# Replanning every engine's instruction order with other planning lengths for transposes and plain products

**Profile.** The page is one execution under the profiler, slowest core; times in us unless marked ns, Lnnn a source line. Parts: engine busy times, 40 slices in busy tenths (PEclk is TensorE's granted clock), DMA queues, the critical chain, the costliest instruction groups (busy, mean ns, idle before and its releaser), DMA issues.

```text
span 139.5 us, 3018 instructions; the slowest of 8 cores (138.5 to 139.5 us)
## 1 busy us (share of the span) xinstructions
PE 132.5 (95%) x1072; PEld 129.8 (93%) x1072; DVE 102.5 (73%) x332; ACT 90.8 (65%) x234; POOL 53.7 (38%) x73
## 2 busy tenths in 40 slices
PE   6989999999999999999999999999999999999950
PEld 6879999999999999999999899999999999999930
DVE  0478888699997869587999987384987985612673
ACT  3767799977686789999967833534697475324220
POOL 1000009969542279999324406320110261420241
PEclk9999999999999999999999999999999999999995
DMA  4999500000000510000000000000000000000112
GB/s 127 199 289 276 223 1 5 0 5 0 0 0 5 50 25 0 7 0 0 2 0 5 2 0 0 5 0 0 0 2 5 0 0 5 0 0 0 42 38 75
DMA packets 2991, 4.86 MB, mean 35 GB/s; under 512 B 544, under 2 KB 1312, under 8 KB 2976
## 3 DMA queue, kind: packets, MB, share of 16 engines
q1 hardware_dynamic: 2976, 4.66, 12.4%
HBM read 4.13 MB, written 0.53 MB: 33 GB/s over the span
## 4 chain that ended last, share of the span: by engine, by line
PE 82%; DVE 7%; DMA 4%; ACT 2%; issue 1%; SPq 1%; POOLq 1%; POOL 0%; DVEq 0%
PE bank L666 10%; PE bank L667 10%; PE bank L673 10%; PE bank L650 6%; PE bank L645 6%; PE bank L646 6%; PE bank L640 6%; PE bank L815 5%; DMA At_f<-adjT 4%; PE bank L727 4%; PE bank L762 3%; PE bank L761 3%; PE bank L767 2%; PE bank L803 1%; PE bank L656 1%; PE bank L659 1%
## 5 line engine op out<-in xcount | busy, mean ns | idle before, releaser
L1187 POOL TENSOR_TENSOR rstd<-rstd,neg_half 128x2 f32<-128x2 f32 x16 | 11.2, 699 | 40.0 <-DVE rstd L1092 40.0
L1183 POOL TENSOR_TENSOR t_lo<-hT,t_hi 128x256 fp32r<-128x256 f32 x16 | 11.8, 738 | 31.3 <-ACT t_hi L865 31.3
L666 PE MATMUL bank<-adjT_hi,n_hi 128*128 128x256 f32 x64 | 16.7, 286 | 0.0
L667 PE MATMUL bank<-adjT_lo,n_hi 128*128 128x256 f32 x64 | 16.5, 282 | 0.0
L865 ACT ACTIVATE n_hi<-bank 128x256 fp32r<-128x256 f32 x24 | 9.4, 390 | 8.7 <-PE bank L762 7.8
L673 PE MATMUL bank<-adjT_hi,n_lo 128*128 128x256 f32 x64 | 12.2, 287 | 0.0
L1021 DVE TENSOR_TENSOR n_lo<-bank,n_hi 128x256 fp32r<-128x256 f32 x24 | 10.1, 420 | 2.9 <-ACT n_hi L865 2.6
L666 PEld LDWEIGHTS bank<-adjT_hi,n_hi 128*128 128x128 f32 x64 | 12.1, 189 | 0.1
L667 PEld LDWEIGHTS bank<-adjT_lo,n_hi 128*128 128x128 f32 x64 | 12.2, 190 | 0.0
L645 PE MATMUL bank<-m_hi,w_hi 128*128 128x256 f32 x40 | 11.6, 293 | 0.0
L1021 DVE TENSOR_TENSOR q_lo<-bank,q_hi 128x256 fp32r<-128x256 f32 x24 | 10.1, 419 | 2.0 <-ACT q_hi L865 1.3
(11 more groups left out here) (155 smaller groups left out, 481.0 us busy)
## 6 DMA issues: line engine op xcount, KB each, us to landing
At_f<-adjT SPq DMA_DIRECT2D x4, 256.0 KB, 6.3
A_f<-adj SPq DMA_DIRECT2D x1, 1024.0 KB, 10.9
late_raw<-late_w SPq DMA_DIRECT2D x1, 576.0 KB, 11.5
x_in<-x SPq DMA_DIRECT2D x2, 256.0 KB, 4.8
out<-x_nat SPq DMA_DIRECT2D x4, 128.0 KB, 1.7
w_raw<-w_w SPq DMA_DIRECT2D x1, 384.0 KB, 7.7
dinv_row<-dinv_scratch SPq DMA_DIRECT2D x1, 256.0 KB, 4.9
u_raw<-u_w SPq DMA_DIRECT2D x1, 128.0 KB, 6.6
```

Source lines behind the costliest of these rows:

```text
L666: pe.matmul(b1, n_hi[k][:, c, :], mat_hi[:, c, own], start=start and c == 0, stop=False)
L667: pe.matmul(b1, n_hi[k][:, c, :], mat_lo[:, c, own], start=False, stop=False)
L1183: pool.tensor_tensor(t_lo[k][:, own], hT[u][:], t_hi[k][:, own].bitcast(F32), ALU.subtract)\
L1187: pool.tensor_tensor(rstd[u][:, 1, :], rstd[u][:, 0, :], neg_half[:, 0:HC], ALU.pow)\
```

**Old kernel.**

| what | value |
|---|---|
| time, median of 3 runs | 141.18 us (141.04 to 141.41) |
| the profiled execution's own time | 141.21 us |
| its span on the slowest core | 139.5 us (138.5 to 139.5 over the cores) |
| TensorE matmul busy | 132.5 us (95%), 1072 instructions |
| VectorE busy | 102.5 us (73%), 332 instructions |
| ScalarE busy | 90.8 us (65%), 234 instructions |
| GpSimd busy | 53.7 us (38%), 73 instructions |
| chain that ended last | TensorE 82%, VectorE 7%, DMA 4%, ScalarE 2% |
| granted TensorE clock by core | 0.990 to 1.000 of full speed |

**Task.**

```python
# layer 0: five steps of a gated graph network, in_matrix = out_matrix = adj
m_in = m_out = einsum('nm,bmd->bnd', adj, h);  av = concat([m_in, m_out], -1)
u3 = h @ u3_w.T + u3_b
z = sigmoid(av @ w3_w.T + w3_b + u3);  r = sigmoid(av @ w4_w.T + w4_b + u3)
hv = tanh(av @ w5_w.T + w5_b + (r * h @ u5_w.T + u5_b));  h = (1 - z) * h + z * hv
# layer 1: two Chebyshev hops (twice with the same adj), concat @ Theta1 + bias, relu
# layer 2: masked attention: exp(8 * tanh(QK / sqrt(128) / 8)) * adj, rows normalised, @ x @ v
# layer 3: Chebyshev of order 3 on the scaled Laplacian of adj, with Ws and bias
x = layernorm(x + layer_i(x, adj))      # after each of the four
```

**Modification.** The planned lengths of a pair of transposes and of the fp32 product `Z x`, and some planned arrival times of inputs, are set to other values, and all planned starts are replaced. Every operation, its tiles, its engine and its semaphores stay; only the order of instructions within each engine's sequence differs. The core of the diff:

```diff
-PASS, TURN = 120, 165
+PASS, TURN = 120, 220
...
-    "Z": [("Z x", "pe", 400, None, "t_copied m_copied"),
+    "Z": [("Z x", "pe", 432, None, "t_copied m_copied"),
...
-ADJT_AT, U_AT, W_AT, BIASES_AT, QK_AT, LATE_AT = (5200, 6900, 7700, 8900), 9500, 12300, 12700, 13300, 21800
-ARRIVES = {"X0 n_hi": (4300, 10400), "X0 turn": (4300, 10400)}
+ADJT_AT, U_AT, W_AT, BIASES_AT, QK_AT, LATE_AT = (5600, 7200, 7900, 8900), 9500, 12300, 12700, 13300, 22000
+ARRIVES = {"X0 n_hi": (4000, 10300), "X0 turn": (4000, 10300)}
...
-    24: (94600, 93715, 99341, 104112), }, "X turn": { 20: (74370, 77718, 85605, 86490),
-    24: (93822, 92937, 98516, 103021), 28: (109974, 111857, 116726, 122603), }, "X0 hT": {
-    0: (4914, 5178, 11542, 11806), }, "X0 n_hi": { 0: (4300, 4607, 10400, 10707), }, "X0 n_lo": {
-    0: (4759, 5094, 10859, 11194), }, "X0 t_hi": { 0: (5962, 6226, 11278, 12070), }, "X0 t_lo": {
-    0: (6714, 7049, 11958, 13050), }, "X0 turn": { 0: (4300, 4465, 10400, 10685), }, "XA hi0": {
+    24: (95914, 94494, 100718, 105489), }, "X turn": { 20: (75010, 78409, 85325, 86745),
+    24: (95081, 93661, 99885, 104398), 28: (111406, 114890, 117942, 122018), }, "X0 hT": {
+    0: (5406, 4614, 11178, 12234), }, "X0 n_hi": { 0: (4000, 4307, 10300, 10607), }, "X0 n_lo": {
+    0: (4459, 4794, 10759, 11094), }, "X0 t_hi": { 0: (4878, 5142, 11970, 11706), }, "X0 t_lo": {
+    0: (5893, 5558, 14255, 13450), }, "X0 turn": { 0: (4220, 4000, 10760, 10300), }, "XA hi0": {
...
-    "adjT hi": (5442, 6900, 7700, 8900,), "adjT lo": (6114, 7572, 8372, 9572,), "biases": (13385,),
+    "adjT hi": (5670, 7200, 7900, 8900,), "adjT lo": (6342, 7872, 8599, 9572,), "biases": (13050,),
...
```

More of the change, by code:

```diff
@@ L222 @@
 PLAN = {
[82 rows of a table removed]
-    23: (80373, 81669, 89385, 90681), 31: (116891, 117291, 125573, 126869), }, "norm moments": {
-    20: (71789, 75378, 81824, 81674), 24: (90708, 87990, 96522, 99113), 28: (107169, 108806, 113649, 118428),
-    32: (129625, 126281, 132942, 132083), }, "norm n_hi": { 20: (74160, 77553, 84936, 84089),
-    28: (109648, 111613, 116035, 120300), }, "norm n_lo": { 20: (74637, 78030, 85458, 84758),
-    28: (110363, 112090, 116512, 120777), }, "norm normed": { 20: (73349, 76818, 84296, 83449),
@@ L310 @@
-    24: (91940, 89222, 97754, 100631), 28: (108956, 110973, 115280, 119660), 32: (130857, 127817, 134507, 133315), },
-    "norm rstd": { 20: (72499, 76088, 82869, 82199), 24: (91210, 88492, 97024, 99901),
-    28: (108184, 109693, 114151, 118930), 32: (130127, 126783, 133777, 132585), }, "norm stats": {
-    20: (71277, 74866, 81289, 80904), 24: (90196, 87478, 96010, 98601), 28: (106657, 108086, 113137, 117916),
-    32: (129113, 125769, 132430, 131571), }, "norm summed": { 20: (70815, 74196, 80569, 80164),
@@ L315 @@
-    24: (89734, 87016, 95548, 97313), 28: (105417, 107319, 112370, 117149), }, "norm var_eps": {
-    20: (72274, 75863, 82101, 81974), 24: (90985, 88267, 96799, 99676), 28: (107959, 109468, 113926, 118705),
-    32: (129902, 126558, 133219, 132360), },
[82 rows of a table added]
+    23: (81229, 83453, 90285, 92749), 31: (121106, 120674, 127038, 129482), }, "norm moments": {
+    20: (72480, 76069, 82530, 82680), 24: (91385, 90723, 97891, 100482), 28: (108546, 111890, 114685, 119644),
+    32: (130989, 128398, 134801, 133942), }, "norm n_hi": { 20: (74745, 78244, 85041, 85553),
@@ new lines @@
+    28: (111169, 114653, 117200, 121516), }, "norm n_lo": { 20: (75222, 78721, 85518, 86218),
+    28: (111646, 115130, 117677, 121993), }, "norm normed": { 20: (74040, 77509, 84401, 84913),
+    24: (93697, 92213, 99123, 102008), 28: (110099, 113661, 116560, 120876), 32: (132221, 129630, 136366, 135174), },
+    "norm rstd": { 20: (73190, 76779, 83055, 83725), 24: (92675, 91483, 98393, 101278),
+    28: (109048, 112931, 115830, 120146), 32: (131491, 128900, 135636, 134444), }, "norm stats": {
@@ L318 @@
+    20: (71968, 75557, 81760, 82145), 24: (90873, 90003, 97379, 99970), 28: (108034, 111378, 114173, 119132),
+    32: (130477, 127886, 134289, 133430), }, "norm summed": { 20: (71506, 74887, 80965, 81425),
+    24: (90388, 89541, 96917, 98737), 28: (106794, 110611, 113003, 118365), }, "norm var_eps": {
+    20: (72965, 76554, 82830, 82957), 24: (92063, 91258, 98168, 101053), 28: (108823, 112706, 114962, 119921),
+    32: (131266, 128675, 135078, 134219), },
 }
 SHARED_PLAN = {
-    "adj hi": (22031, 22815, 23642, 24426,), "adj lo": (24900, 27680, 29800, 31880,),
@@ L321 @@
-    "adjT hi": (5442, 6900, 7700, 8900,), "adjT lo": (6114, 7572, 8372, 9572,), "biases": (13385,),
-    "degree": (28275, 31940, 34215, 35380,), "diagonal": (27020, 31220, 33300, 34660,), "dinv": (40072,),
-    "dinv row": (40172,), "keep warm": (4630, 7204,), "lap diagonal": (51782, 54672, 57562, 61082,),
-    "lap hi": (54408, 56995, 60656, 63601,), "lap lo": (59752, 61722, 64452, 65842,),
-    "lap rows": (50172, 52422, 55312, 58202,), "lap scaled": (53440, 56121, 59475, 62727,), "negative": (42083,),
[3 rows of a table removed]
+    "adj hi": (22162, 23040, 23730, 24821,), "adj lo": (24546, 26666, 28746, 32186,),
@@ new lines @@
+    "adjT hi": (5670, 7200, 7900, 8900,), "adjT lo": (6342, 7872, 8599, 9572,), "biases": (13050,),
+    "degree": (28806, 30886, 32491, 35471,), "diagonal": (28086, 30166, 31526, 34306,), "dinv": (38973,),
+    "dinv row": (39073,), "keep warm": (4440, 7432,), "lap diagonal": (50683, 52933, 55823, 58713,),
+    "lap hi": (53528, 56473, 58847, 62721,), "lap lo": (59353, 60743, 62773, 64803,),
+    "lap rows": (49073, 51323, 53573, 56463,), "lap scaled": (51989, 54670, 57973, 60347,), "negative": (39200,),
[3 rows of a table added]
```

**Effect.** Change in run time: +0.52%.

| | before | after |
|---|---|---|
| time, median of 21 executions | 141.27 us | 142.28 us |
| ratio after / before, 95% interval | | 1.0052 (1.0036 to 1.0069) |
| profiled execution, span of the slowest core | 139.5 us | 140.8 us |
| spans of the other seven cores in it | 138.5 to 139.3 us | 139.2 to 140.6 us |

What follows compares the result with a forecast made beforehand. TensorE was taken to bound the kernel almost everywhere; half of 1.3 us of small gaps won back, head and end costing nothing: 141.2 - 0.6 = 140.6 us, range 139.5 to 141.8 us.

Steps and rivals of the forecast that it cites:

- TensorE bounds the kernel and its 1072 instructions stay: Almost everywhere after the head: TensorE shows no long wait, so a new order can only win or lose small gaps.
- The head's slack absorbs a conversion that comes 0.65 us later: Head: first adjT_hi conversion (0.62 us) moves back about 0.65 us; TensorE held until 8.57 us anyway, so no cost.
- The new order wins back 0.6 us of about 1.3 us of small gaps: Gaps at 71 to 79 us (0.5 us), 12 to 22 (0.4), 97 to 112 (0.4); half won back.
- The end stays: Kernel's end: the last transposes, norm and store form the same chain, so no change there.
- The way to the other side: Gated steps and norms: later VectorE chains lose 0.1 to 0.2 us in five or six places; 142.0 us; slower 0.21.

**Why the prediction was wrong.**

The prediction was 140.6 us, 0.6 us faster; the measured change is 0.7 us slower by the ratio (1.0052, 1.0036 to 1.0069; the medians are 142.28 and 141.27 us).

**The main cause is TensorE's clock in the head, on one core of eight.** The new order puts two more copies on ScalarE ahead of the conversion of the first adjacency chunk (the matrix arrives in four), which starts at 6.16 us and not at 5.63 us. TensorE stands idle for 0.69 us or more before its first adjacency product, where it stood idle for 0.14 us on cores of the kernel before whose clock was still low. On one core of the traced execution the clock then did not rise by 6.8 us, as on the other seven, but at 10.55 us, and until then the products started 0.21 us apart and not 0.117 us: this core took 13.79 us to complete its first 5 us of work, where an ordinary one took 12.46 us. One core in eight had a span of 140.2 us or more (20 of 160), and the metric is the slowest of eight, so 14 of 20 executions show it: 142.31 us in the median, 141.37 us for the other six. With only that conversion and its low part put back ahead of the last two copies, the new order took 141.55 us, 1.000 of the kernel before (0.9975 to 1.0024). With the conversion left late and two more idle products (products whose results nobody reads) in the gap it took 141.46 us, 1.0003 (0.9983 to 1.0023), although its first adjacency product starts no earlier (6.85 us in the median of the cores, with and without them); of 80 core spans one was at 140.2 us or more. The old order with that conversion made late took 142.07 us, with 12 of 72 core spans at 140.2 us or more against 6 of 248 without it. The old order with its idle products there left out, and its conversion where it was, had the clock rise only at 9.6 to 10.6 us on four of eight cores, and took 141.72 us, 1.0028 (1.0009 to 1.0047). The late clock of the new order itself was traced on one core of one execution; that it makes most of the 20 slow spans is inferred from these runs.

**Step by step.**

- *TensorE bounds the kernel and its 1072 instructions stay.* Right: 132.5 us busy in both.
- *The head's slack absorbs a conversion that comes 0.65 us later, since the second chunk holds TensorE until 8.57 us.* This is the step that failed: it put the cost at nothing, and the cost measured 1.3 us on the core with the late clock (13.79 against 12.46 us). The conversion came 0.53 us later and the waiting work was indeed absorbed: in the old order with only this conversion made late, the median core took 139.1 us, as before. But the step treated the idle time as free. It looked at one core, the slowest of the profiled execution, and did not ask what the idle time does to a clock that had not risen yet, nor what a cost on one core in eight means for a metric that takes the slowest. The trace of the kernel before had the warning: its first adjacency products on core 4 took 0.58 and 0.38 us and later ones 0.28 us, so the clock was rising at that very moment (the trace's record has the rise at 6.89 us).

```profile
6.30 0.58 PE L659 MATMUL bank<-adjT_hi,n_hi 128*128 128x256 f32 x1
6.68 0.38 PE L660 MATMUL bank<-adjT_hi,n_lo 128*128 128x256 f32 x1
6.90 0.28 PE L659 MATMUL bank<-adjT_hi,n_hi 128*128 128x256 f32 x1
```

- *The new order wins back 0.6 us of about 1.3 us of small gaps.* Wrong in size and sign. Here time is compared at equal amounts of TensorE's work, medians of eight cores. In the stretch where layer 0 meets the norms (60 to 75 us of work) the new order did win, 15.42 against 15.66 us, and 0.13 us in the layers behind. But the steps of layer 0 lost more, 0.48 us between 12 and 60 us of work and 0.19 us between 5 and 12. Sum: +0.19 + 0.48 - 0.24 - 0.13 = +0.30 us, and the median core is at 139.4 us against 139.1 us. The mis-sized term is the win of 0.6 us, a loss of 0.3 us in its place: the plan moved gaps and did not close them on balance. How much of these 0.3 us the slowest core shows is open: the new order with two more idle products is at 1.0003, and its interval of 0.2% to either side would just hold them.
- *The end stays.* Right: 5.05 us from the last TensorE instruction to the end before, 5.07 us after.
- *The way to the other side: moved gaps that add up to 142.0 us.* The time came close to it, but that is luck for this rival: moved gaps gave 0.3 us on the median core, and the larger part came with the late clock, which it did not name.

Not every slow core has a late clock. In the profiled execution one core, the slowest, waited 2.18 us for its second chunk to land and took 140.8 us. What makes a chunk late was not examined. The kernel before has spans of 140.2 us or more too, in 6 of 31 executions, and none of them was traced; at its rate of 6 in 248 some 4 of the new kernel's 20 would be slow without the change (an estimate). The mean granted clock of a whole core does not tell a late rise: it was 0.999 on the late core, 0.999 on two undisturbed cores of the same execution, and 0.988 on the core whose clock rose latest, at 10.58 us, in the old order without the idle products.

The Trainium skill's page "TensorE: Matmul & The Clock Gate", section "Part 1: The HAM clock gate (the "warmup" mystery)", says that the gate passes one of two rates only and that its watch over the engine runs freely: "it doesn't reset when your kernel starts", so the moment of the rise varies with where the first products fall. The traces agree on the two rates (0.21 and 0.11 to 0.12 us) and on the varying moment. That page of the Trainium skill gives the variation as half a microsecond to either side; here it was from 4.60 to 7.33 us over the eight cores of the kernel before, and 10.55 us behind the gap, and the measurement decides.

**What to carry to other kernels.**

Idle time on TensorE before its clock has risen was not free here, even where a later wait would swallow it: the products or fills that bridge to the first real work belong to the plan, and a conversion that the first product needs goes ahead of copies that nothing waits for yet. Where the metric is the slowest of several cores, compare the head on every core and in many executions, since a cost that one core in eight shows made most of the change of the time here. A planned length closer to the trace did not make each stretch better: count started products by stretch to see where the new order won and where it lost.

**What the runs showed of the hardware that was not expected.**

- The moment of the clock's rise differs by core and execution with the same instructions (4.60 to 7.33 us in the kernel before). With 0.7 to 1 us of idle time at this point it came only at 10.55 us on one core of eight of the new kernel, and at 9.62 to 10.58 us on four of eight of the old order without its idle products (one traced execution each).
- The stretch table's granted clock reads 1.00 between 4 and 12 us on the core with the late clock just as on the others. On every core the trace's clock records begin with the rise, here at 10.55 us, so the time before it counts as full speed, and in the table only the low count of products shows the half rate:

```profile
4.00:12.00 8.00, 7.31 (x40) 7.02 (x39) 5.50 (x12) 5.36 (x14) 0.00 (x0) 1.00 0.94 238
```

That is core 7 of the kernel after, and this is core 4 in the same stretch:

```profile
4.00:12.00 8.00, 7.15 (x52) 6.75 (x51) 5.88 (x14) 6.29 (x18) 0.00 (x0) 1.00 0.92 250
```

Core 7 is 7.31 us busy with 40 instructions, where core 4 has 52 with 7.15 us busy. A busy share that is high with few instructions is the sign to look for.
